# Three bf16 parts in place of two fp32r parts for the scores of an attention kernel, with the orders of all engines laid anew

## The chip, the cores and the metric

The kernel runs on all 8 cores of one Trainium2 chip. Each core computes 4 of the 32 sequences on its own; no data pass between cores. The metric is the device time of the slowest core in microseconds. A core has five engines with a queue each: TensorE (PE; its weight loads are listed apart as PEld), VectorE (DVE), ScalarE (ACT), GpSimd (POOL) and SyncE (SP), which here only issues DMA transfers. An engine takes its instructions in the order in which the program lists them; semaphores order the engines against one another.

## The reference, cut to what matters

For x of shape (32, 256, 128) a causal linear attention with a residual and a layer norm comes first; its result then goes through the part that the change touches, softmax attention with 16 heads of 8 values, and through a mixture of 8 experts of which 2 are taken:

```python
q_in = rope(x);  q = (q_in @ Wq.T + bq);  k = (q_in @ Wk.T + bk);  v = x @ Wv.T + bv
scores = einsum('bqhd,bkhd->bhqk', q, k) * scale          # causal
attn = softmax(scores);  ctx = einsum('bhqk,bkhd->bqhd', attn, v)
x1 = layer_norm(x + ctx @ out_proj_w.T + out_proj_b)
gates = softmax(x1 @ gate_w.T + gate_b);  top 2 of 8 experts
out = layer_norm(x + layer_norm(x1 + moe))
```

## The kernel before

One core holds 4 batches of 256 tokens (two tiles of 128). A first stage computes the linear attention for two pairs of batches (functions whose names begin with `lin_`, then `statistics0`, `moments0`, `root0`, `norm0`, `rotary`). Then every batch b goes through these steps, and the batches overlap:

- PE turns the normed input (`inputs`), ACT copies it out of PSUM (L965), PE forms queries and keys (`queries_keys`, L558). ACT writes their high part (`high_parts`, L975), DVE the rest (`low_parts`, L1349), both as fp32r, into `hl`, 128 partitions by 4 by 256.
- SP copies these rows from SBUF to SBUF into a stack `qk_st` (`stack_rows`, L410 and L413): three transfers of 256 KB, each into 8 partitions four apart, for the pairs high and high, high and low, low and high. A product over the partitions of the stack then sums the three products of a score.
- `a_unit(b, c, n)` forms scores with the queries on the partitions, for a group c of 4 heads. Part n = 0 is one bf16 mask product of 512 columns (L588) and four products of 128 columns (L591); parts 1 and 2 have two products of 256 columns (L596) and a mask product of 256 (L599). DVE takes the maximum of each bank (`maxima`, L1363, 128x512). There are 12 such units in a batch, in three banks.
- After every 6 units PE turns the maxima (`maxima_turned`, L613), ACT copies their high part (`maxima_high`, L992), DVE forms the rest (`maxima_low`, L1370), and SP puts both into two more rows of the stack (`maxima_rows`, L419), against rows of -1 on the side of the keys.
- `b_unit(b, c, n)` forms the scores once more, now with the keys on the partitions and less the maximum: n = 0 and 1 are two products of 256 columns (L634), n = 2 four of 128 columns (L639). ACT takes the exponential (`exps`, L1008), POOL clears what lies above the diagonal (`causal`, L1778), PE weighs the values (`weighted`, L655 and L657).
- Then the output projection, the norms, the gate, the experts and the store (`by_token` to `norm3`).

There is no planner in the code: at the end of each engine's block stands a written list of calls, and that list is the order on that engine. SP's list is its queue of transfers too. All DMA but one transfer is issued by SP.

Of the kernel before, what the change touches and what calls it, by code (L numbers as in the profile page):

```python
# [30 lines left out]
P = 128  # L31
# [22 lines left out]
ROWS_HI, ROWS_MID, ROWS_LO = 0, 64, 33  # L54
ROW_STEP = 4
ROW_MAX = 126
NSTACK = 3
# [37 lines left out]
def build(nc, xt_d, x_d, pack_d, eb_d, out_d):  # L95
# [3 lines left out]
    with ExitStack() as ctx:  # L99
# [57 lines left out]
        hl = ring("hl", 2, [P, 4, T], F32R)  # L157
        qk_st = ring("qk_st", 3, [P, H, 2, T], F32R)
# [22 lines left out]
        m_hl = ring("m_hl", 2, [HH, 2, T], F32R)  # L181
# [126 lines left out]
        hi_ready = signal("hi_ready")  # L308
        lo_ready = signal("lo_ready")
# [4 lines left out]
        a_used = signal("a_used", UNITS)  # L314
        mT_ready = signal("mT_ready", 2)
        mhi_ready = signal("mhi_ready", 2)
        mlo_ready = signal("mlo_ready", 2)
        m_landed = [signal(f"m_landed{h}", 2, 16) for h in range(2)]
# [61 lines left out]
        def _(sp):  # L380
# [14 lines left out]
            def stack_rows(b):  # L395
# [11 lines left out]
                rows = [qk_st[i][row:row + ROW_STEP * (HD - 1) + 1:ROW_STEP, :, :, :].rearrange("d h n t -> d (h n t)").bitcast(F32)  # L407
                        for row in (ROWS_HI, ROWS_MID, ROWS_LO)]

                sp.dma_start(rows[0], hl[k][:, 0:3:2, :].bitcast(F32)).then_inc(stack_landed[b].sem, 16)  # L410
                sp.wait_ge(lo_ready.sem, lo_ready.at(b))
                for dst, parts in ((rows[1], slice(0, 4, 3)), (rows[2], slice(1, 3))):
                    sp.dma_start(dst, hl[k][:, parts, :].bitcast(F32)).then_inc(stack_landed[b].sem, 16)  # L413

            def maxima_rows(b, hf):

                sp.wait_ge(mlo_ready.sem, mlo_ready.at(b, hf + 1))
                for r in range(2):
                    sp.dma_start(q_st[b % 3][ROW_MAX + r:ROW_MAX + r + 1, hf * HH:(hf + 1) * HH, :].bitcast(F32),  # L419
                                 m_hl[hf][:, r, :].bitcast(F32)).then_inc(m_landed[hf].sem, 16)  # L420
# [6 lines left out]
            features(1)  # L427
            inputs(1)
            section(1)
            inputs(0)  # L430
            section(2)
            section(3)
            stack_rows(0)
            stack_rows(1)
            maxima_rows(0, 0)
            maxima_rows(0, 1)
            expert_bias()
# [16 lines left out]
        def _(pe):  # L454
# [86 lines left out]
            def inputs(b):  # L541
# [3 lines left out]
                if b == 1:  # L545
                    pe.wait_ge(v_stored.sem, v_stored.at(0))
                elif b > 1:
                    pe.wait_ge(mlo_ready.sem, mlo_ready.at(b - 2))
# [13 lines left out]
            def values(b):  # L562
                pe.wait_ge(lo_ready.sem, lo_ready.at(b))
# [39 lines left out]
            def maxima_turned(b, hf):  # L603

                pe.wait_ge(a_used.sem, a_used.at(b, HALF * (hf + 1)))
                if hf == 1:
                    pe.wait_ge(mlo_ready.sem, mlo_ready.at(b, 1))
                elif b + 1 < NB:
                    pe.wait_ge(v_stored.sem, v_stored.at(b + 1))
                else:  # L610
                    pe.wait_ge(mlo_ready.sem, mlo_ready.at(b - 1))
                for t in range(NT):
                    last = nc.tensor.transpose(MA[0:HH, t * P:(t + 1) * P], mx[b % 2][:, t, hf * HH:(hf + 1) * HH],  # L613
                                               ident)
                last.then_inc(mT_ready.sem, 1)

            def b_unit(b, c, n):
# [13 lines left out]
                if n < 2:  # L631
                    for g in (2 * n, 2 * n + 1):
                        h = G * c + g
                        last = mm(bank_[:, (g % 2) * T:(g % 2 + 1) * T], k_st[i][:, h, 0:P],  # L634
                                  q_st[i][:, h, :], start=True, stop=True)
                else:
                    for g in range(G):
                        h = G * c + g
                        last = mm(bank_[:, g * P:(g + 1) * P], k_st[i][:, h, P:T],  # L639
                                  q_st[i][:, h, P:T], start=True, stop=True)  # L640
# [91 lines left out]
            lin_values(0)  # L732
            lin_output(0)
            first_warm(9)
# [1237 lines left out]
```

## Time and profile before

| what | value |
|---|---|
| time, median of 3 runs | 141.27 us (141.21 to 141.55) |
| time of the profiled execution | 141.38 us |
| span of its slowest core (core 4) | 139.8 us (1.6 us lie around it) |
| spans of the 8 cores | 137.2 to 139.8 us |
| busy in the span: PE, DVE, ACT, POOL | 110.5, 98.7, 71.0, 69.2 us |
| mean granted TensorE clock, core 4 | 0.955 |

The profile is of one execution. The table gives sums over the span. A timeline lists an engine's instructions with their start; neighbours with the same line are merged into one row, whose time reaches from the first start to the last end. Matmuls overlap in the array, so the step from one to the next is shorter than the duration of one. A table of stretches gives each engine's busy time between two moments.

### The profile page before, as it was taken

Reading aid. Unit: us, or ns where it says so; the run is one execution under the profiler, and the core shown is the slowest. Engines: PE = TensorE matmul, PEld = TensorE weight load, DVE = VectorE, ACT = ScalarE, POOL = GpSimd, SP = SyncE. Lnnn points to the kernel's source line nnn. Section 1 sums busy time; section 2 is a strip of 40 time slices with the busy share of each in tenths; the row PEclk is TensorE's granted clock in tenths of the full one; section 3 lists DMA queues with packets and bytes.
Section 4 is the critical chain, followed back from the end, with each engine's and each line's share of the span. In section 5 each row is a group of like instructions: output and inputs, shape, how many; then the busy total and the mean of one; then the engine's idle time right before and its main releaser. Section 6 shows DMA issues by size and latency. Waiting matters only on the chain.

```text
span 139.8 us, 3445 instructions; the slowest of 8 cores (137.2 to 139.8 us)
## 1 busy us (share of the span) xinstructions
PE 110.5 (79%) x943; PEld 90.3 (65%) x953; DVE 98.7 (71%) x317; ACT 71.0 (51%) x181; POOL 69.2 (49%) x79
## 2 busy tenths in 40 slices
PE   0197948966989999999999999999987895987000
PEld 0064627644868887798787968989767794667000
DVE  3924687454999568558985696884876686887981
ACT  4043514342115876967575636567769757436050
POOL 7999100601995688333261964363858934233000
PEclk9999995999999999999999999999999999999655
DMA  1997100053500033000510000000000010000102
GB/s 38 272 270 250 46 0 7 8 142 93 178 34 4 9 92 142 2 7 13 165 57 0 12 0 0 5 7 2 2 5 0 0 42 5 0 0 0 40 0 77
DMA packets 5940, 7.08 MB, mean 51 GB/s; under 512 B 417, under 2 KB 4769, under 8 KB 5922
## 3 DMA queue, kind: packets, MB, share of 16 engines
q1 hardware_dynamic: 5778, 6.77, 16.0%
q10 hardware_dynamic: 144, 0.10, 0.5%
q8 instruction: 8, 0.13, 0.4%
q14 instruction: 10, 0.08, 0.2%
HBM read 3.07 MB, written 0.52 MB: 26 GB/s over the span
## 4 chain that ended last, share of the span: by engine, by line
PE 50%; DVE 22%; issue 12%; DMA 8%; ACT 4%; DVEq 1%; POOL 1%; SPq 0%; ACTq 0%; POOLq 0%
PE bank L634 5%; PE bank L591 5%; PE bank L655 5%; PE bank L596 5%; DMA qk_st<-hl 4%; PE bank L639 4%; DMA pack<-params 4%; DVE mx L1363 3%; PE bank L477 3%; PE bank L724 3%; DVE x_in L1474 2%; PE bank L558 2%; DVE st L1280 2%; PE bank L599 2%; PE bank L696 2%
## 5 line engine op out<-in xcount | busy, mean ns | idle before, releaser
L1363 DVE TENSOR_REDUCE mx<-bank 128x2 f32<-128x512 f32 (+1 forms) x48 | 30.5, 680 | 4.9 <-PE bank L591 2.6
L1008 ACT ACTIVATE shared<-bank 128x512 f32<-128x512 f32 x48 | 27.1, 596 | 13.4 <-PE bank L639 5.8
L1778 POOL TENSOR_SCALAR_AFFINE_SELECT shared<-shared 128x1024 f32<-128x1024 f32 x16 | 17.4, 1092 | 16.5 <-ACT shared L1008 16.5
L724 PE MATMUL bank<-w_hl,x_hl 128*128 128x256 f32 x96 | 15.6, 280 | 0.0
L596 PE MATMUL bank<-qk_st 126*128 126x256 f32 x64 | 13.8, 310 | 0.3 <-DVE mx L1363 0.3
L634 PE MATMUL bank<-qk_st 128*128 128x256 f32 x64 | 13.6, 312 | 0.0
L724 PEld LDWEIGHTS bank<-w_hl,x_hl 128*128 128x128 f32 x96 | 13.6, 188 | 0.0
L1065 ACT ACTIVATE ve<-mv,eps_tile 128x2 f32<-128x2 f32 x16 | 4.7, 295 | 14.6 <-DVE mv L1286 14.6
L591 PE MATMUL bank<-qk_st 126*128 126x128 f32 x64 | 12.0, 309 | 0.0
L655 PE MATMUL bank<-shared,v_aug 128*32 128x256 f32 x128 | 10.6, 390 | 0.7 <-POOL shared L1778 0.7
L1760 POOL MEMSET qk_st<- 128x4096 f32 x3 | 10.5, 3512 | 0.4 <-POOLq L1966 0.4
L1789 POOL TENSOR_TENSOR rot_c<-xh,pack 128x256 f32<-128x256 f32 x3 | 1.9, 634 | 17.3 <-DVE xh L1297 17.3
L596 PEld LDWEIGHTS bank<-qk_st 126*128 126x128 f32 x64 | 9.8, 191 | 1.0 <-issue 0.9
L722 PE MATMUL bank<-eb_st,ones_r 128*128 128x256 f32 x32 | 9.8, 307 | 0.7 <-DVE x_in L1474 0.7
L634 PEld LDWEIGHTS bank<-qk_st 128*128 128x128 f32 x64 | 9.3, 190 | 1.3 <-issue 1.2
L639 PE MATMUL bank<-qk_st 128*128 128x128 f32 x64 | 10.1, 280 | 0.0
L591 PEld LDWEIGHTS bank<-qk_st 126*128 126x128 f32 x64 | 9.7, 192 | 0.5
L1474 DVE SCALAR_TENSOR_TENSOR x_in<-bank,gate,x_in 128x128 f32<-128x128 f32 x32 | 8.9, 343 | 1.6 <-PE bank L724 1.5
L477 PE MATMUL bank<-shared,pack 128*64 128x256 f32 x16 | 3.9, 639 | 6.5 <-DMA pack<-params 6.5
L599 PE MATMUL bank<-above_b,ident_b 128*128 128x256 bf16 x32 | 9.1, 284 | 0.0
L639 PEld LDWEIGHTS bank<-qk_st 128*128 128x128 f32 x64 | 8.6, 192 | 0.2
L1349 DVE SCALAR_TENSOR_TENSOR hl<-bank,pack,hl 128x256 fp32r<-128x256 f32 x8 | 3.5, 480 | 5.4 <-ACT hl L975 5.4
(144 smaller groups left out, 254.1 us busy)
## 6 DMA issues: line engine op xcount, KB each, us to landing
qk_st<-hl SPq DMA_DIRECT2D x12, 256.0 KB
pack<-params SPq DMA_DIRECT2D x1, 780.0 KB, 11.8
pack<-params SPq DMA_DIRECT2D x1, 705.0 KB, 10.9
shared<-xt SPq DMA_DIRECT2D x2, 256.0 KB, 5.1
x_in<-x SPq DMA_DIRECT2D x2, 256.0 KB, 7.7
out<-u_lin SPq DMA_DIRECT2D x4, 128.0 KB, 1.9
pack<-params SPq DMA_DIRECT2D x1, 385.0 KB, 7.2
qk_st<-m_hl SPq DMA_DIRECT2D x16, 8.0 KB
```

What stands on the lines that cost most here:

```text
L591: last = mm(bank_[:, g * P:(g + 1) * P], q_st[i][0:ROW_MAX, h, 0:P], k_st[i][0:ROW_MAX, h, 0:P], start=False, stop=g == G - 1)
L596: mm(bank_[:, (g % 2) * T:(g % 2 + 1) * T], q_st[i][0:ROW_MAX, h, P:T], k_st[i][0:ROW_MAX, h, :], start=g % 2 == 0, stop=False)
L599: last = mm(own, ident_b[:, :], above_b[:, 0:2 * P].rearrange("p (g x) -> p g x", g=2), start=False, stop=True)
L634: last = mm(bank_[:, (g % 2) * T:(g % 2 + 1) * T], k_st[i][:, h, 0:P], q_st[i][:, h, :], start=True, stop=True)
L639: last = mm(bank_[:, g * P:(g + 1) * P], k_st[i][:, h, P:T], q_st[i][:, h, P:T], start=True, stop=True)
L655: mm(PV[rows, col:col + T], v_aug[b % 3][:, 0, h, :], probs[c % 2][:, 0:3:2, g, :], start=True, stop=False)
L724: last = mm(dst, x1_hl[b % 2][:, part, t * P:(t + 1) * P], w_hl[:, w_part, cols], start=False, stop=(part, w_part) == (0, 1))
L1008: run(dst, src, ACT.Exp, scale=SCALE).then_inc(b_used.sem, 1)
L1363: vec.tensor_reduce(dst, query_bank(b, slot)[:, :].rearrange("p (g x) -> p g x", g=heads), AX.X, ALU.max).then_inc(a_used.sem, 1)
L1474: vec.scalar_tensor_tensor(acc[:, t, k % 2, :], expert_bank(b, ep)[:, t * EW + i * D:t * EW + (i + 1) * D], gate[:, t, 2 * ep + i:2 * ep + ...
L1760: gp.memset(k_st[i][:, :, :].bitcast(F32), -1.0).then_inc(k_st_set.sem, 1)
L1778: gp.affine_select(out=blocks, in_=blocks, compare_op=ALU.is_ge, fill=0.0, base=0, pattern=[[0, 2 * G], [1, P]], channel_multiplier=-1).th ...
```

## The change

Queries and keys are split into three bf16 parts (high, middle, low) in place of two fp32r parts, and so are the maxima. The stack `qk_st` becomes bf16, half as large, and has six groups of 8 rows (all products of parts but middle and low, low and middle, low and low) in place of three, and three rows of maxima in place of two. So its four kinds of matmul (L591, L596, L634, L639) become bf16 with 125 or 128 rows. ACT has a new step, the middle part of 512 columns. DVE forms first an fp32 rest (as `low_parts` before), then the low part from two SBUF tiles. The maxima are split by four small DVE instructions before they are turned, and ACT copies all three parts at once. SP issues six transfers of 128 KB in place of three of 256 KB for a stack, and three rows in place of two for each half of the maxima. `values` and the waits on the maxima hang on the new semaphores. The lists of all five engines are laid anew.

```diff
-ROWS_HI, ROWS_MID, ROWS_LO = 0, 64, 33
+HIGH, MIDDLE, LOW = range(3)
+PAIRS = ((HIGH, HIGH, 0), (HIGH, MIDDLE, 64), (MIDDLE, HIGH, 1), (MIDDLE, MIDDLE, 65), (HIGH, LOW, 2), (LOW, HIGH, 66))
-ROW_MAX = 126
-NSTACK = 3
+ROW_MAX = 125
+ROW_END = ROW_MAX + 3
+NSTACK = len(PAIRS)
...
-        hl = ring("hl", 2, [P, 4, T], F32R)
-        qk_st = ring("qk_st", 3, [P, H, 2, T], F32R)
+        parts = ring("parts", 2, [P, 6, T], BF16)
+        rest = sb("rest", [P, 2, T])
+        qk_st = ring("qk_st", 3, [P, H, 2, T], BF16)
...
-                sp.dma_start(rows[0], hl[k][:, 0:3:2, :].bitcast(F32)).then_inc(stack_landed[b].sem, 16)
-                sp.wait_ge(lo_ready.sem, lo_ready.at(b))
-                for dst, parts in ((rows[1], slice(0, 4, 3)), (rows[2], slice(1, 3))):
-                    sp.dma_start(dst, hl[k][:, parts, :].bitcast(F32)).then_inc(stack_landed[b].sem, 16)
+                for n, (qp, kp, row) in enumerate(PAIRS):
+                    if n == 1:
+                        sp.wait_ge(mid_ready.sem, mid_ready.at(b))
+                    elif n == 4:
+                        sp.wait_ge(lo_ready.sem, lo_ready.at(b))
+                    dst = qk_st[i][row:row + ROW_STEP * (HD - 1) + 1:ROW_STEP, :, :, :].rearrange("d h n t -> d (h n t)")
+                    sp.dma_start(dst, parts[k][:, qp:kp + 4:kp + 3 - qp, :]).then_inc(stack_landed[b].sem, 16)
...
-                pe.wait_ge(a_used.sem, a_used.at(b, HALF * (hf + 1)))
+                pe.wait_ge(m_low_ready.sem, m_low_ready.at(b, hf + 1))
...
+            def middle_parts(b):
+                act.wait_ge(rest_ready.sem, rest_ready.at(b))
+                run(parts[b % 2][:, MIDDLE:MIDDLE + 4:3, :], rest[:, :, :], ACT.Copy).then_inc(mid_ready.sem, 1)
...
-                run(m_hl[hf][:, 0, :], MA[0:HH, 0:T], ACT.Copy).then_inc(mhi_ready.sem, 1)
+                run(m_rows[hf][:, :], MA[0:3 * HH, 0:T], ACT.Copy).then_inc(mT_copied.sem, 1)
...
+                    last = vec.scalar_tensor_tensor(rest[:, n, :], MA[:, n * T:(n + 1) * T], cut["b_qk"][:, n:n + 1],
+                                                    parts[b % 2][:, 3 * n + HIGH, :], ALU.add, ALU.subtract)
...
             def low_parts(b):
+                dve.wait_ge(mid_ready.sem, mid_ready.at(b))
+                vec.tensor_tensor(parts[b % 2][:, LOW:LOW + 4:3, :], rest[:, :, :],
+                                  parts[b % 2][:, MIDDLE:MIDDLE + 4:3, :], ALU.subtract).then_inc(lo_ready.sem, 1)
...
+            def maxima_parts(b, hf):
+                vec.tensor_copy(part[:, :, HIGH, :], m).then_inc(m_high_ready.sem, 1)
+            def maxima_rest(b, hf):
+                vec.tensor_tensor(m_rest[:, :, :], m, part[:, :, HIGH, :], ALU.subtract).then_inc(m_rest_ready.sem, 1)
+                dve.wait_ge(m_rest_ready.sem, m_rest_ready.at(b, hf + 1))
+                vec.tensor_copy(part[:, :, MIDDLE, :], m_rest[:, :, :]).then_inc(m_middle_ready.sem, 1)
             def maxima_low(b, hf):
-                vec.tensor_tensor(m_hl[hf][:, 1, :], MA[0:HH, 0:T], m_hl[hf][:, 0, :].bitcast(F32),
-                                  ALU.subtract).then_inc(mlo_ready.sem, 1)
+                vec.tensor_tensor(part[:, :, LOW, :], m_rest[:, :, :], part[:, :, MIDDLE, :],
+                                  ALU.subtract).then_inc(m_low_ready.sem, 1)
```

Of the lists, the beginnings on SP, PE and ACT, and the two halves of the first batch's maxima on DVE:

```diff
 SP:   features(0) features(1)
-      inputs(1) section(1) inputs(0) section(2) section(3) stack_rows(0) stack_rows(1)
+      section(1) section(2) inputs(0) section(3) inputs(1) stack_rows(0) stack_rows(1) expert_bias()
 PE:
-      lin_output(0) first_warm(9) lin_scores(1) inputs(0) value_bias_turned() lin_keys(1) first_warm(2) queries_keys(0)
+      value_bias_turned() lin_output(0) lin_keys(1) first_warm(9) lin_scores(1) inputs(0) first_warm(2) queries_keys(0)
...
-      a_unit(1, 0, 1) maxima_turned(0, 1) a_unit(1, 0, 2) a_unit(1, 1, 0) b_unit(0, 0, 0)
+      a_unit(1, 0, 1) a_unit(1, 0, 2) maxima_turned(0, 1) b_unit(0, 0, 0)
 ACT:
-      lin_v(0) keys_by_token(0) lin_v(1) feature_parts(1) lin_o(0) mask()
+      lin_v(0) mask() keys_by_token(0) feature_parts(1) lin_v(1) lin_o(0)
 DVE:
-      key_sums(1) denominator_terms(1) norm0(0)
+      norm0(0) ... denominator_terms(1) rest_parts(0) low_parts(0)
...
-      maxima(0, 5) maxima(0, 6) maxima(0, 7) maxima_low(0, 0)
+      maxima(0, 5) maxima_parts(0, 0) maxima_rest(0, 0) moments0(3) maxima_low(0, 0) maxima(0, 6)
-      maxima(0, 11) maxima(1, 0) statistics0(3) moments0(3) maxima_low(0, 1)
+      maxima(0, 11) maxima_parts(0, 1) maxima_rest(0, 1) maxima_low(0, 1) maxima(1, 0)
```

## Rows read from the trace of the kernel before

**Rows 1.** Stretches of core 4: start:end, length, busy per engine, clock, DMA share, GB/s.

```profile
4.00:6.00 2.00, 0.00 (x0) 0.00 (x0) 2.00 (x1) 0.00 (x0) 2.00 (x2) 1.00 1.01 302
...
34.00:40.75 6.75, 6.18 (x47) 5.25 (x47) 6.10 (x12) 0.76 (x2) 6.27 (x6) 1.00 0.38 115
...
43.80:97.00 53.20, 52.66 (x524) 45.01 (x530) 38.62 (x95) 35.74 (x79) 26.84 (x31) 1.00 0.11 34
...
97.00:110.00 13.00, 11.32 (x106) 9.85 (x105) 9.46 (x40) 9.78 (x27) 9.35 (x14) 1.00 0.01 3
```

**Rows 2.** The chain that ended last, 25 to 45 us: start, length, what.

```profile
25.74 0.48 ACT hl L975
...
27.96 5.53 DMA qk_st<-hl
...
33.83 0.38 PE bank L588
...
42.65 0.38 PE bank L613 x2
...
44.00 0.52 PE bank L634 x4
```

**Rows 3.** Timeline of PE around 16, 45 and 53 us: start, length, line, shapes, count.

```profile
16.44 1.89 PE L461 MATMUL bank<-above_b,ident_b 128*128 128x512 bf16 x8
...
45.13 0.64 PE L639 MATMUL bank<-qk_st 128*128 128x128 f32 x4
45.62 0.47 PE L634 MATMUL bank<-qk_st 128*128 128x256 f32 x2
45.93 0.43 PE L596 MATMUL bank<-qk_st 126*128 126x256 f32 x2
46.20 0.28 PE L599 MATMUL bank<-above_b,ident_b 128*128 128x256 bf16 x1
...
53.00 0.39 PE L588 MATMUL bank<-above_b,ident_b 128*128 128x512 bf16 x1
...
53.62 0.46 PE L634 MATMUL bank<-qk_st 128*128 128x256 f32 x2
```

**Rows 4.** Groups by line and shape: xcount | busy us, mean ns | idle before.

```profile
L639 PEld LDWEIGHTS bank<-qk_st 128*128 128x128 f32 x64 | 8.6, 192 | 0.2
...
L599 PEld LDWEIGHTS bank<-above_b,ident_b 128*128 128x128 bf16 x32 | 3.1, 97 | 1.4
...
L1349 DVE SCALAR_TENSOR_TENSOR hl<-bank,pack,hl 128x256 fp32r<-128x256 f32 x8 | 3.5, 480 | 5.4 <-ACT hl L975 5.4
...
L1370 DVE TENSOR_TENSOR m_hl<-bank,m_hl 8x256 fp32r<-8x256 f32 x8 | 3.2, 405 | 2.6 <-ACT m_hl L992 2.6
...
L1265 DVE TENSOR_TENSOR shared<-bank,pack 128x384 f32<-128x384 f32 x4 | 2.0, 552 | 2.3 <-PE bank L494 2.2
```

**Rows 5.** Timeline of DVE and POOL around 80 us.

```profile
79.30 2.38 POOL L1828 TENSOR_TENSOR w_hl<-pack,w_hl 128x1024 fp32r<-128x1024 f32 x1
...
80.69 1.01 DVE L1427 TENSOR_TENSOR lgd<-lg,top 128x16 f32<-128x16 f32 x1
```

**Rows 6.** One line's durations in ns: least, median, most.

```profile
L1427 DVE TENSOR_TENSOR lgd<-lg,top x4: 165/348/1009, 80.7 to 125.5; 128x16 f32<-128x16 f32 x4
```

**Rows 7.** SP's first issue of the third stack, then stretches of 1 us.

```profile
48.41 0.68 SPq L410 DMA_DIRECT2D qk_st<-hl  x1
...
50.00:51.00 1.00, 1.00 (x11) 0.95 (x10) 1.00 (x2) 1.00 (x3) 1.00 (x2) 1.00 0.43 43
...
52.00:53.00 1.00, 1.00 (x20) 0.55 (x18) 0.41 (x2) 0.38 (x2) 0.86 (x1) 1.00 0.54 189
```

**Rows 8.** Timeline of ACT and PE in the first stage, 22 to 25 us.

```profile
22.54 0.60 ACT L965 ACTIVATE xqT<-bank 128x512 f32<-128x512 f32 x1 [3.73 <-PE bank L552]
...
23.73 1.54 PE L558 MATMUL bank<-xqT,pack 128*128 128x256 f32 x4
```

**Rows 9.** The page, part 6: a parameter transfer, KB, us from issue to landing.

```profile
pack<-params SPq DMA_DIRECT2D x1, 705.0 KB, 10.9
```

More of the change, by code:

```diff
@@ L427, in _ @@
             features(1)
+            section(1)
+            section(2)
+            inputs(0)
+            section(3)
             inputs(1)
[L429 to L432, printed above, removed]
             stack_rows(0)
             stack_rows(1)
+            expert_bias()
             maxima_rows(0, 0)
             maxima_rows(0, 1)
-            expert_bias()
             stack_rows(2)
@@ L752, in _ @@
             a_unit(0, 1, 1)
-            values(1)
             a_unit(0, 1, 2)
@@ L794, in _ @@
             maxima_turned(1, 1)
+            weighted(0, 3)
+            inputs(3)
             a_unit(2, 0, 0)
+            b_unit(1, 0, 0)
+            by_token(0, 0)
+            b_unit(1, 0, 1)
+            by_token(0, 1)
             a_unit(2, 0, 1)
-            b_unit(1, 0, 0)
-            b_unit(1, 0, 1)
-            weighted(0, 3)
+            queries_keys(3)
             a_unit(2, 0, 2)
-            inputs(3)
             b_unit(1, 0, 2)
+            context_turned(0)
+            a_unit(2, 1, 0)
@@ L819, in _ @@
             a_unit(2, 2, 0)
+            values(3)
+            b_unit(1, 2, 0)
+            weighted(1, 0)
+            b_unit(1, 2, 1)
+            a_unit(2, 2, 1)
+            weighted(1, 1)
+            maxima_turned(2, 0)
+            b_unit(1, 2, 2)
+            a_unit(2, 2, 2)
             b_unit(1, 3, 0)
+            a_unit(2, 3, 0)
+            a_unit(2, 3, 1)
             b_unit(1, 3, 1)
-            maxima_turned(2, 0)
-            weighted(1, 1)
-            a_unit(2, 2, 1)
-            a_unit(2, 2, 2)
@@ L864, in _ @@
+            maxima_turned(3, 0)
+            b_unit(2, 3, 0)
             a_unit(3, 2, 2)
             a_unit(3, 3, 0)
+            experts(0, 2)
+            b_unit(2, 3, 1)
+            b_unit(2, 3, 2)
+            a_unit(3, 3, 1)
+            a_unit(3, 3, 2)
+            x1_turned(1)
+            experts(0, 3)
             weighted(2, 2)
@@ L974, in high_parts @@
                 for n in range(2):
-                    last = run(hl[b % 2][:, 2 * n, :], MA[:, n * T:(n + 1) * T], ACT.Identity,
+                    last = run(parts[b % 2][:, 3 * n + HIGH, :], MA[:, n * T:(n + 1) * T], ACT.Identity,
                                bias=cut["b_qk"][:, n:n + 1])
                 last.then_inc(hi_ready.sem, 1)
+            def middle_parts(b):
+                act.wait_ge(rest_ready.sem, rest_ready.at(b))
+                run(parts[b % 2][:, MIDDLE:MIDDLE + 4:3, :], rest[:, :, :], ACT.Copy).then_inc(mid_ready.sem, 1)
             def values(b):
@@ L1600, in _ @@
             maxima(0, 5)
+            maxima_parts(0, 0)
+            maxima_rest(0, 0)
+            moments0(3)
+            maxima_low(0, 0)
             maxima(0, 6)
             maxima(0, 7)
-            maxima_low(0, 0)
             maxima(0, 8)
@@ L1607, in _ @@
             maxima(0, 11)
+            maxima_parts(0, 1)
+            maxima_rest(0, 1)
+            maxima_low(0, 1)
             maxima(1, 0)
-            statistics0(3)
-            moments0(3)
-            maxima_low(0, 1)
             maxima(1, 1)
+            maxima(1, 2)
             norm0(3)
-            maxima(1, 2)
             maxima(1, 3)
             maxima(1, 4)
-            low_parts(2)
             maxima(1, 5)
+            maxima_parts(1, 0)
+            rest_parts(2)
+            maxima_rest(1, 0)
             maxima(1, 6)
             maxima(1, 7)
+            maxima(1, 8)
+            low_parts(2)
             maxima_low(1, 0)
-            maxima(1, 8)
             maxima(1, 9)
@@ L1664, in _ @@
             combine(0, 0)
+            maxima(3, 4)
+            maxima(3, 5)
+            residual(1)
+            maxima_parts(3, 0)
+            statistics1(1)
+            maxima_rest(3, 0)
+            moments1(1)
             maxima_low(3, 0)
```

382 lines of the change are left out of this document (190 added, 192 removed).

## The prediction, made before the changed kernel was run

> **What bounds the kernel now.** I read the page's busy sums first (they stand in the table above): PE leads, DVE is not far behind, and neither fills the span. The sums hide stages, so the table of stretches came next. From 43.8 to 97.0 us PE is busy 52.66 of 53.20 us at full granted clock, DVE only 38.62 and ACT 35.74: there PE alone sets the pace [rows 1]. From 34.0 to 40.75 it is DVE, 6.10 of 6.75 [rows 1], since the first batch has only score banks to reduce. After 97 no engine is full (PE 11.32 of 13.00) [rows 1]; the end is a chain of small steps of the last batches. Before 34 the chain of waits shows one path: queries and keys, their high part (25.74 us), the transfer of the stack (27.96 us, 5.53 long), the first score product (33.83) [rows 2]. So a matmul made cheaper pays between 43.8 and 97 and nearly nowhere else, while the new vector steps cost most between 34 and 44, and new steps ahead of the stack cost all they take before 34.
>
> **PE, matmuls in bf16.** Four products of 128 columns in a b unit take 45.62 - 45.13 = 0.49 us, 0.12 each; the next two of 256 columns take 45.93 - 45.62 = 0.31 [rows 3]. The n = 0 part of an a unit takes 53.62 - 53.00 = 0.62 for 512 mask columns and four of 128 [rows 3]. Pure streaming is cheaper: eight bf16 products of 512 columns take 1.89, with some 0.39 for a single one, so (1.89 - 0.39)/7 = 0.214 each, 0.054 per 128 columns [rows 3]. So products of 128 columns are held by the weight load, which lasts 192 ns on these tiles against 97 ns for a bf16 one [rows 4]. The price of a 128-column bf16 product with its own weights isn't shown. Its bounds are 0.054 (streaming) and 0.097 (the load not overlapped at all); I take 0.07, nearer the streaming end, as the fp32r step of 0.12 is already 0.07 under its load of 0.192.
>
> The gain of a unit is then: b with n = 2, 0.49 - 4 x 0.07 = 0.21 (0.10 to 0.27); a with n = 0, 0.62 - 0.214 - 0.28 = 0.13 (0.02 to 0.19); b with n < 2, 0.31 - 2 x 0.107 = 0.10 at most, nothing at least, I take 0.06. An a unit with n > 0 gains nothing: two of 256 take 46.20 - 45.93 = 0.27 at best [rows 3], about streaming. From 43.8 to 97 there are 52/4 = 13 b units with n = 2, 26 with n < 2 and some 11 a units with n = 0, so 2.7 + 1.6 + 1.4 = 5.7 us; bounds 1.5 and 8.2. Turning the maxima stays two products of 128 columns.
>
> The Trainium skill (TensorE: Matmul & The Clock Gate, Back-to-back issue gap) gives about 81 ns for a 128-column product with its weight load in a stream. By it the 5.7 would be an estimated 4.6; the trace of before has no such stream.
>
> **DVE, the parts.** The rest costs what `low_parts` costs now (2 x 0.48 [rows 4]). New is the low part over 512 columns: 128x384 takes 0.55 [rows 4], so by about 1 ns per column some 0.68 us per batch. Each half of the maxima gets four instructions on 128x16, at 0.165 and more each [rows 6], and three hand-overs within DVE of 0.1 to 0.2 each, about 1.2 us, in place of one of 0.405 [rows 4]: 0.8 more, eight times. From 43.8 to 97 lie six halves and two batches: 6 x 0.8 + 2 x 0.8 = 6.4 us with hand-overs. DVE's floor there goes from 38.6 to 45.0 us.
>
> **The middle stage.** PE's floor becomes 52.7 - 5.7 = 47.0 us, DVE's 45.0. Before, PE ran full because DVE had 14 us of slack; with 2 us it can't follow every bank at once, and both have three score banks between them. I charge 2.5 us for that (0 to 5). So 53.2 becomes about 47.0 + 0.5 + 2.5 = 50.0: **-3.2** (-7.7 to +1). Off the path here: ACT's middle part (0.60 as 128x512 [rows 8], twice) beside 17 us of idle ACT time; POOL's memsets, halved in size.
>
> **The stage of the first maxima (34 to 44 us).** DVE is full, so 2 x 0.8 lie on the path. The new order moves one batch-0 step (`moments0(3)`, two short instructions that overlap in part, 0.25 by the least length in [rows 6]) into it. Before, PE waited for the last maximum to turn it at 42.65 and began b units at 44.00 [rows 2]. Now `maxima_turned(0, 1)` stands ahead of the first b unit and waits for the low part of the second half, behind all that DVE has added: 1.85 later, less 0.4 for an a unit that PE has done meanwhile and 0.4 of waits that go: **+1.0** (0.3 to 2).
>
> **The front (to 34 us).** Three parts. (a) The order: `queries_keys(0)` had its input at 23.14 (22.54 + 0.60) but began at 23.73 behind other PE work [rows 8], now moved behind it: -0.55. (b) ACT's `mask` moves ahead of `keys_by_token(0)` and waits for a parameter section of 705 KB that took 10.9 us from issue [rows 9]; two other transfers of 256 KB each are no longer in front of it. If it lands by 12 us the cost is about 0.2, if at 14 it is about 1.5; I take 0.4. (c) The stack. Before, the third issue begins 1.8 us behind the high part (about 26.2) and the stack lands at 33.5, 7.3 behind it [rows 2]. Bytes start to move some 2.4 us behind the first issue (48.41, and 43 GB/s in the stretch 50 to 51) and then run at about 189 GB/s [rows 7], 4.1 us for 768 KB. Now: rest 2 x 0.48 less some overlap, middle 0.60 and two hand-overs make 1.7; five issues of 0.68 [rows 7] follow, the last one begins 1.7 + 4 x 0.68 = 4.4 behind the high part; 2.4 to its first byte and 0.7 for 128 KB make 7.5. By bytes alone it is 1.7 + 2.4 + 640/189 = 7.5. So +0.2. The low part lies beside three issues. Sum: -0.55 + 0.4 + 0.2 = **0** as far as this can tell (-0.8 to +1.5).
>
> **The end (after 97 us).** Three b units with n = 2 and six others: 3 x 0.21 + 6 x 0.06 = 1.0 of PE time, where PE mostly waits; no new DVE step lies there. **-0.5** (-1.2 to +0.5). SP's other queue: one more issue (0.68) for each half of the maxima, and `expert_bias` moved ahead of the maxima; the b units of later batches come several us after the maxima, which hides both, and costs 0.68 where it doesn't. `values` waits for the rest as it did for the low part: nothing.
>
> **Sum.** 0 + 1.0 - 3.2 - 0.5 = -2.7 against 141.38, the profiled execution (span 139.8 and 1.6 around): 138.7. The median lies 0.1 under that execution, so **138.6**.
>
> **The rivals.**
> (1) The transfers pay by the piece, not by the byte. The pieces fall from 1 KB to 512 bytes and their number doubles. For it: 189 GB/s [rows 7] is well below the 302 of larger pieces at the start [rows 1]. Against it: the DMA share is 0.54 in the steady stretch [rows 7], what half of the 16 engines kept full would show, and 8 partitions are written. Price: 768 KB take 8.2 in place of 4.1 us, so 4.1 at the front and some 1 at the third stack: 143.5, slower. It decides once a stack takes over 2.9 us more than the byte rule gives. Chance 0.13.
> (2) DVE becomes the bound through POOL. One tiny DVE instruction with two SBUF inputs took 1.01 us and ended at 81.70, with a POOL instruction that ended at 81.68 [rows 5]; of its four runs the median is 0.348 and the least 0.165 [rows 6]. The old steps read PSUM and one SBUF tile; the new low part and two of the four small ones read two SBUF tiles, and the copies may wait too. With 0.348 - 0.165 = 0.18 on each of the four, a half costs 0.7 more, which is 4.2 for the six halves in the middle: DVE's floor 49.2 passes PE's 47.0, and with the coupling the stage takes 53; the first maxima pay 1.4 more: 143, slower. Chance 0.13. The Trainium skill (SBUF — State Buffer, Who interferes with whom) states an exclusive lock between such Vector instructions and GpSimd's. The row at 80.69 agrees [rows 5].
> (3) bf16 weight loads overlap no better, 0.097 per product: PE gains 1.5, the coupling is 0.5, so -0.5 in the middle: 141.1, no change. Chance 0.12.
> (4) All gains come: PE 8.2, coupling 0.5, front -0.8, first maxima +0.3, end -1.2: 132.5 to 134.5. Chance 0.10.
> (5) PE waits at `maxima_turned` for DVE's chain of four in each of the six later halves, 0.5 us each with no cover, as each product now waits for the last part and not for the last maximum: 3 more, 141.6, no change. Chance 0.07.
>
> **How the numbers follow.** Forecast 0.45 (135.5 to 140.8 by the bounds of the coupling and of the matmul step), the rivals 0.13, 0.13, 0.12, 0.10 and 0.07. The range that leaves out 2 in 10 reaches from 134.3 to 143.2. A measurement tells about 0.3% (0.4 us) from no change: faster is 0.45 + 0.10 and some 0.05 of (3), 0.60; same is 0.05 of (3) and of (5) each, 0.10; slower is (1), (2) and what is left of (3) and (5), 0.30.
>
> **What would show it.** Right: four 128-column products in 0.25 to 0.32 us; the middle stage 3 to 4 us shorter with DVE over 85% busy; b units starting about 1 us later than 44.0; the first score product within 1 us of 33.8. Wrong: score products waiting for a stack after 35 (1); small DVE instructions of over 0.3 us beside POOL (2); unchanged steps (3). A granted clock below 1.00 in the middle would spoil the sum altogether.

## The result and the profile after

The changed kernel takes 146.78 us (median of four runs, 145.40 to 147.12) beside 141.41 for the kernel before on the same chip: a ratio of 1.035 (95% interval 1.030 to 1.039), **slower**. The forecast was 138.6, and the range ended at 143.2. The ratios here leave out executions that fell into a second, slower state; of the stage rows further down, those of two runs (POOL as memsets; by ACT, two parts) come from profiles in that state. The profiled execution took 146.51 us, with a span of 145.0 on core 5, the slowest; the other spans are 141.8 to 143.0.

Four moments on each core show where the time went: the start of the first high part, of the first score product, of the first b unit, and of the last logits product. The three stages between them, as medians over the 8 cores:

| kernel | high part to first score product | to first b unit | to last logits product |
|---|---|---|---|
| before | 8.6 us | 10.0 us | 80.6 us |
| after | 10.0 us | 10.9 us | 82.2 us |

What lies ahead of these stages and behind them stays within 0.4 us. Core 3 (spans 137.8 and 141.8) shows the median case, so most rows below are its rows. Core 5, the slowest, is 1.3 us above the median in the first stage, where its granted clock was 0.73 (25 to 30 us) and 0.59 (30 to 35) and core 3 had 1.00, and 1.3 above it in the last.

The stretches of core 3 after the change answer to [rows 1] (start:end, length, busy per engine and instructions, clock, DMA share, GB/s):

```profile
34.00:41.00 7.00, 4.73 (x37) 2.48 (x35) 6.69 (x16) 0.88 (x3) 4.07 (x4) 1.00 0.34 94
...
44.00:97.00 53.00, 46.13 (x493) 34.70 (x496) 45.71 (x111) 34.74 (x73) 26.39 (x30) 0.97 0.12 33
97.00:110.00 13.00, 11.71 (x137) 8.86 (x128) 8.91 (x42) 10.75 (x29) 7.52 (x12) 1.00 0.01 3
```

PE, which was full from 43.8 to 97, is now busy 46.13 of 53.00 us. DVE has risen from 38.62 to 45.71. So neither engine fills the stage, and yet it isn't shorter. The waits of PE on core 3 (total us, times, longest) name the place:

```profile
PE bank L626 <- DVE m_parts L1406: 7.6, 6, 2.0
...
PE bank L601 <- DVE mx L1385: 0.9, 2, 0.6
...
PE bank L601 <- DMA qk_st<-parts: 0.4, 1, 0.4
```

L626 is the turning of the maxima, L1406 the last of DVE's four small steps. Over the 8 cores this wait is 6.7 to 7.7 us; the corresponding one before was 0.5 (one wait at L613 on core 3). On core 3 two of the six (1.66 and 0.73 us) end ahead of the first b unit, four (0.65, 1.96, 1.17 and 1.39) behind it; at the last two turnings PE does not wait. Waits for score banks (L601) and for the stack are small.

The matmuls did what was asked of them. The timeline of PE on core 5 answers to [rows 3]:

```profile
49.45 0.38 PE L601 MATMUL bank<-above_b,ident_b 128*128 128x512 bf16 x1
49.67 0.39 PE L604 MATMUL bank<-qk_st 125*128 125x128 bf16 x4
49.90 0.38 PE L647 MATMUL bank<-qk_st 128*128 128x256 bf16 x2
50.12 0.39 PE L652 MATMUL bank<-qk_st 128*128 128x128 bf16 x4
50.34 0.38 PE L609 MATMUL bank<-qk_st 125*128 125x256 bf16 x2
```

Each row is 512 columns, and each begins 0.22 to 0.23 us behind the one before, whether it is one product or four: 0.055 us for 128 columns. A b unit with n = 2 fell from 0.49 to 0.22 us.

What ends late is DVE's chain. Its timeline with POOL's and PE's on core 5 (start, length, line; in brackets the idle time ahead):

```profile
78.20 1.09 POOL L1834 TENSOR_SCALAR_AFFINE_SELECT shared<-shared 128x1024 f32<-128x1024 f32 x1 [0.93 <-ACT shared L1025]
78.51 0.82 DVE L1394 CAST m_parts<-mx 128x16 bf16<-128x16 f32 x1 [0.17 <-DVE mx L1385]
...
79.24 0.41 DVE L1443 TENSOR_TENSOR x_hl<-bank,x_hl 128x256 fp32r<-128x256 f32 x1
79.26 2.35 POOL L1884 TENSOR_TENSOR w_hl<-pack,w_hl 128x1024 fp32r<-128x1024 f32 x1
79.57 2.07 DVE L1399 TENSOR_TENSOR m_rest<-mx,m_parts 128x16 f32<-128x16 f32 x1
...
81.75 0.17 DVE L1401 CAST m_parts<-m_rest 128x16 bf16<-128x16 f32 x1
82.03 0.17 DVE L1406 TENSOR_TENSOR m_parts<-m_rest,m_parts 128x16 bf16<-128x16 f32 x1
...
82.45 0.37 PE L626 MATMUL bank<-ident_b,m_parts 128*24 128x128 bf16 x2 [1.39 <-DVE m_parts L1406]
```

Undisturbed, each small step takes 0.17 us. Here the cast ends 0.04 us behind one POOL instruction and the rest 0.03 behind the next, the picture of [rows 5]. From 78.51 to 82.20 the four steps and one other take 3.7 us, and PE stands in front of them with b units and a units queued behind. Other chains are long by DVE's own list: that of the first half of batch 1 lasts 5.9 us on core 3 (47.96 to 53.83), with `rest_parts`, three maxima and `low_parts` between its steps; PE comes there late and waits 0.65. The longest wait, 1.96, stands behind a chain of 1.7 us with no other step in it, in which the rest took 0.87 us.

### The profile page after: what moved, and what is told of

Read it like the earlier page. It is cut to its first block, busy times and chain, and to the rows that moved or that the text cites. A ratio compares the mean times of both kernels' runs of the same rounds, so it can differ in the third digit from the quotient of the medians.

```text
span 145.0 us, 3542 instructions; the slowest of 8 cores (141.8 to 145.0 us)
## 1 busy us (share of the span) xinstructions
PE 107.5 (74%) x953; PEld 78.5 (54%) x953; DVE 107.1 (74%) x345; ACT 74.2 (51%) x185; POOL 61.5 (42%) x79
## 4 chain that ended last, share of the span: by engine, by line
PE 35%; DVE 31%; issue 19%; ACT 5%; DMA 4%; DVEq 2%; POOL 1%; ACTq 0%; POOLq 0%
DVE mx L1385 6%; DMA pack<-params 4%; DVE st L1301 3%; DVE m_rest L1399 3%; PE bank L609 3%; PE bank L647 3%; PE bank L668 3%; PE bank L737 2%; DVE x_in L1510 2%; PE bank L490 2%; PE bank L571 2%; PE bank L542 2%; DVE mv L1307 2%; PE bank L612 1%; PE bank L709 1%
## 5 line engine op out<-in xcount | busy, mean ns | idle before, releaser
L609 PE MATMUL bank<-qk_st 125*128 125x256 bf16 x64 | 12.3, 276 | 0.3
L647 PE MATMUL bank<-qk_st 128*128 128x256 bf16 x64 | 12.2, 285 | 0.2 <-ACT shared L1025 0.2
L1070 ACT ACTIVATE shared<-bank,gate 128x128 f32<-128x128 f32 x24 | 6.9, 372 | 2.3 <-PE bank L737 2.0
L626 PE MATMUL bank<-ident_b,m_parts 128*24 128x128 bf16 x16 | 2.3, 226 | 7.4 <-DVE m_parts L1406 7.2
L1009 ACT ACTIVATE m_rows<-bank 24x256 bf16<-24x256 f32 x8 | 3.0, 373 | 8.6 <-PE bank L626 8.4
L601 PE MATMUL bank<-above_b,ident_b 128*128 128x512 bf16 x16 | 6.4, 398 | 1.3 <-DVE mx L1385 0.9
L670 PE MATMUL bank<-shared,v_aug 128*32 128x128 f32 x128 | 7.1, 282 | 0.0
L647 PEld LDWEIGHTS bank<-qk_st 128*128 128x128 bf16 x64 | 5.4, 102 | 2.4 <-issue 1.8
L735 PEld LDWEIGHTS bank<-eb_st,ones_r 128*128 128x128 f32 x32 | 6.0, 188 | 1.3 <-issue 1.1
L609 PEld LDWEIGHTS bank<-qk_st 125*128 125x128 bf16 x64 | 5.3, 99 | 2.5 <-issue 1.3
## 6 DMA issues: line engine op xcount, KB each, us to landing
x_in<-x SPq DMA_DIRECT2D x2, 256.0 KB, 10.9
```

The lines of the kernel that those rows point to most:

```text
L609: mm(bank_[:, (g % 2) * T:(g % 2 + 1) * T], q_st[i][0:ROW_MAX, h, P:T], k_st[i][0:ROW_MAX, h, :], start=g % 2 == 0, stop=False)
L647: last = mm(bank_[:, (g % 2) * T:(g % 2 + 1) * T], k_st[i][0:ROW_END, h, 0:P], q_st[i][0:ROW_END, h, :], start=True, stop=True)
L670: last = mm(PV[rows, col + P:col + T], v_aug[b % 3][:, 1, h, :], probs[c % 2][:, 1, g, :], start=False, stop=True)
L735: mm(dst, ones_r[:, 0:P], eb_st[:, cols], start=True, stop=False)
L1070: last = run(gated[:, 2 * n + i, t, :], expert_bank(b, ep)[:, t * EW + i * D:t * EW + (i + 1) * D], ACT.Copy, scale=gate[:, t, 2 * ep + i: ...
```

## The experiments

Four theories stood at the start. **A**: DVE's split of the maxima costs the time, as a chain in front of PE, as load on DVE, or both. **B**: PE's idle time lets its granted clock fall, and that costs time of its own. **C**: the new orders are worse. **D**: the six transfers make the front longer. The table has the three stages of each run's profile (medians of 8 cores) and the ratio to the kernel before, measured on the same chip.

| run | to first score product | to first b unit | to last logits | ratio (95%) |
|---|---|---|---|---|
| after | 10.0 | 10.9 | 82.2 | 1.035 (1.030 to 1.039) |
| high part only | 10.0 | 9.6 | 76.0 | 0.978 (0.970 to 0.986) |
| split set aside | 10.2 | 10.0 | 80.0 | 1.004 (0.999 to 1.009) |
| turned later | 9.8 | 10.6 | 81.0 | 1.016 (1.009 to 1.024) |
| POOL as memsets | 10.6 | 10.7 | 79.4 | 1.002 (0.998 to 1.007) |
| set aside and memsets | 10.4 | 10.0 | 77.2 | 0.985 (0.976 to 0.995) |
| waits filled | 9.8 | 11.3 | 82.7 | 1.034 (1.026 to 1.042) |
| old orders | 10.5 | 17.1 | 91.2 | 1.140 (1.128 to 1.153) |
| maxima by ACT alone | 9.8 | 8.8 | 74.8 | 0.962 (0.953 to 0.972) |
| the same, old orders | 10.6 | 11.4 | 79.8 | 1.026 (1.016 to 1.036) |
| before, high part only | 8.5 | 9.6 | 80.7 | 1.007 (1.003 to 1.012) |
| by ACT, three transfers | 9.2 | 9.2 | 74.8 | 0.961 (0.953 to 0.968) |
| by ACT, two parts | 9.2 | 8.8 | 75.5 | 0.952 (0.943 to 0.961) |

**High part only.** Three of the four small steps go. The maximum is subtracted from all scores of a query alike, so any value near it serves the softmax.

```diff
-                pe.wait_ge(m_low_ready.sem, m_low_ready.at(b, hf + 1))
+                pe.wait_ge(m_high_ready.sem, m_high_ready.at(b, hf + 1))
 DVE: maxima_parts(b, hf)
-     maxima_rest(b, hf) maxima_low(b, hf)
```

> Only the high part of the maxima is formed (one vector instruction of the four per half); the middle and low rows are zero, still turned, copied and sent, and PE waits for the high part. All lists stay. Theory A (DVE and its chain of four in front of the turned maxima set the pace of the middle): some 1.3 us of instructions and 0.3 us of hand-overs leave each half, about 9 us of DVE time in the middle, the waits of PE at the turned maxima (7 us for the eight) go nearly away, and the time falls to 137 to 140 us. Theory C (the new orders cost the time): 145 to 146.5 us, and PE waits at the same places for something else. Theory D (the six transfers and the longer front cost it): 144 to 145.5 us, the front unchanged.

The ratio falls from 1.035 to 0.978: with queries and keys still in three parts, the kernel is faster than before. The wait at L626 shrinks to 0.7 us on core 3. This is theory A, and C and D can't hold for the sum.

**Split set aside.** It parts the chain from the load: DVE does all four steps, PE waits for the first.

```diff
-                pe.wait_ge(m_low_ready.sem, m_low_ready.at(b, hf + 1))
+                pe.wait_ge(m_high_ready.sem, m_high_ready.at(b, hf + 1))
-                vec.tensor_copy(part[:, :, MIDDLE, :], m_rest[:, :, :]).then_inc(m_middle_ready.sem, 1)
+                vec.tensor_copy(m_aside[hf][:, :, MIDDLE, :], m_rest[:, :, :]).then_inc(m_middle_ready.sem, 1)
```

> All four vector instructions on the maxima stay in their places, but the middle and low parts go to a tile that nothing reads; PE waits for the high part alone, as in the run with the high part only. So DVE's load is that of the changed kernel and only the chain in front of PE is short. If the chain is what costs (PE stands in order behind DVE's last small step): 138.5 to 141 us, middle 60 to 62 us. If DVE's load is what costs: 143.5 to 146 us, middle 64 to 66 us.

1.004 lies between the two values expected: both are true. The chain in front of PE is worth 0.031 of the time (1.035 less 1.004), about 4.3 us, the load on DVE 0.026 (1.004 less 0.978), about 3.7. The chain's share holds a cost of the clock: from 46 to 97 us the granted clock falls on all eight cores of the changed kernel and on none here (what that costs is under "Waits filled"). The stretch from 44 to 97 us on core 3:

```profile
44.00:97.00 53.00, 47.50 (x526) 34.94 (x524) 47.56 (x120) 35.81 (x78) 27.36 (x31) 1.00 0.12 33
```

DVE is busy 47.56, and PE's waits now stand at the score banks, 3.3 us at the first product of an a unit (six times, at most 0.7):

```profile
PE bank L602 <- DVE mx L1388: 3.3, 6, 0.7
...
PE bank L627 <- DVE m_parts L1397: 1.1, 2, 0.8
```

**Turned later.** If the chain costs by where PE meets it, a shift by one or two calls in PE's list should give most of it back.

```diff
 PE:
-      maxima_turned(1, 0) a_unit(1, 3, 1) b_unit(0, 3, 1)
+      a_unit(1, 3, 1) b_unit(0, 3, 1) maxima_turned(1, 0)
...
-      maxima_turned(2, 1) weighted(1, 3) b_unit(2, 0, 1)
+      weighted(1, 3) b_unit(2, 0, 1) maxima_turned(2, 1)
```

> All steps of the changed kernel; on PE each of the eight turnings of the maxima stands one or two calls later in the list, behind work that needs nothing of DVE's chain (0.2 to 1.2 us of products each, some 4.5 us in all); all other lists stay. If the order in which PE meets the chain is what the chain costs: the 7 us of waits there fall by 2 to 4 us and the time to 143 to 145 us, near the 142.4 of the run with the chain taken off. If the waits only move to the next place where PE needs DVE or a later b unit: 146 to 147.5 us.

The wait falls from 7.6 to 1.7 us on core 3, and 0.018 of the time comes back, some 2.6 us of the chain's 4.3:

```profile
PE bank L626 <- DVE m_parts L1406: 1.7, 3, 0.9
```

So some 2.6 of the chain's 4.3 us (1.4 to 3.8 by the intervals) hung on where PE meets it. That includes the clock, which from 46 to 97 us now falls on two cores (2 and 7) and not on eight. The load stays.

**POOL as memsets, with the whole chain and with the split set aside.** Both test whether the small steps are long because of POOL. The low part of the expert weights, the biases and the affine step behind the first norm are left out of the result.

```diff
-                gp.tensor_tensor(w_hl[:, 1, :], w_expert, w_hl[:, 0, :].bitcast(F32),
-                                 ALU.subtract).then_inc(w_lo_set.sem, 1)
+                gp.memset(w_hl[:, 1, :].bitcast(F32), 0.0).then_inc(w_lo_set.sem, 1)
...
-                gp.tensor_tensor(xb_ln2[b][:, :, :], xh[b][:, :, :], over_tiles("ln2_b"),
-                                 ALU.add).then_inc(xb_ready.sem, 1)
+                gp.memset(xb_ln2[b][:, :, :], 0.0).then_inc(xb_ready.sem, 1)
```

> The low part of the expert weights, the inputs with their biases and the affine step behind the first norm, all two-input instructions on POOL, become memsets of zero, so these values are left out of the result; all else stays. Theory A with contention (the small vector instructions are long because they wait for POOL): the rest of the maxima falls from a mean of 0.59 to 0.25 us or less, the casts from 0.35 to 0.2, DVE gets back some 5 us in the middle and the time is 142 to 144 us. Theory A without contention (the number of instructions and hand-overs is what costs): means within 0.05 us of the old ones, 145.5 to 146.8 us. Theories C and D: 145.5 to 146.8 us.

> The run with the middle and low parts of the maxima set aside, and POOL's low expert weights, biases and affine step as memsets (left out of the result). The load of the small vector instructions is left and POOL's two-input work beside them is gone. If POOL's work makes most of that load (2.08 us for one 128x16 instruction): first b unit to last logits 76.5 to 78 us against 80.0, time 138.5 to 140.5 us. If the number of instructions does: 79 to 80 us, 141.5 to 142.5 us.

Durations (ns; least, median, most) on core 3, first with the split set aside, then with POOL's memsets as well:

```profile
L1402 DVE TENSOR_TENSOR m_rest<-mx,m_parts x8: 161/288/2082, 39.8 to 95.8; 128x16 f32<-128x16 f32 x8
```

```profile
L1402 DVE TENSOR_TENSOR m_rest<-mx,m_parts x8: 157/174/871, 38.1 to 90.7; 128x16 f32<-128x16 f32 x8
L1404 DVE CAST m_aside<-m_rest x8: 175/176/1060, 38.3 to 90.9; 128x16 bf16<-128x16 f32 x8
```

The rest's median falls to the undisturbed value, and its longest from 2.08 to 0.87. With the split set aside, 1.004 becomes 0.985, so POOL makes 0.019, some 2.6 of the load's 3.7 us. The memsets also shorten POOL's own steps (the low expert weights from 2.36 to 0.97 us), and no run parts that from the shorter vector steps. With the whole chain, 1.035 becomes 1.002: PE's waits of 1.17 and 1.39 us on core 3 are gone, and the longest stays at 1.95, where the rest still takes 0.87 us. Durations near 1 us remain, the cast's 1.06 among them; the memsets left POOL's `affine_select` as it was. The Trainium skill (SBUF — State Buffer, Who interferes with whom) states that a vector instruction with two SBUF inputs contends with a GpSimd instruction that reads SBUF, and that casts can enter a mode that contends too. The rows at 79.57 and 78.51 agree.

**Waits filled.** Theory B. On core 3 the clock fell behind the second long wait (idle 1.96 us, ending at 58.43). The two stretches there:

```profile
57.00:59.00 2.00, 0.57 (x6) 0.38 (x10) 1.62 (x4) 1.39 (x3) 0.59 (x1) 0.92 0.03 8
59.00:62.00 3.00, 3.00 (x26) 2.07 (x19) 0.56 (x1) 1.42 (x3) 0.00 (x0) 0.50 0.01 3
```

PE was busy 0.57 of 2.00 us, then worked three full us at a granted clock of 0.50 (1.2 of 2.4 GHz), and DVE had almost nothing to do (0.56).

```diff
+                for _ in range(5):
+                    mm(MA[:, :], ident_b[:, :], above_b[:, :], start=True, stop=True)
+                pe.wait_ge(m_low_ready.sem, m_low_ready.at(b, hf + 1))
```

> In the changed kernel, PE fills each of the eight waits ahead of the turned maxima with five bf16 products of 512 columns (1.1 us at full clock) whose result the turned maxima overwrite. If the fall of the granted clock behind these waits costs time of its own: clock 1.00 from 44 to 105 us on all cores and 1 to 2 us less, 144.5 to 145.8 us. If the clock comes back by itself at little cost: 146.3 to 148 us, as some fillers outlast the wait.

The clock stays at 1.00 from 44 to 97 us:

```profile
44.00:97.00 53.00, 50.73 (x517) 36.01 (x515) 46.30 (x113) 34.51 (x72) 26.37 (x30) 1.00 0.13 33
```

The time doesn't follow: 1.034 against 1.035, the last stage 82.7 against 82.2. But that does not make the low clock free. The fourth and the fifth turning of the maxima, first in the changed kernel on core 3, where the clock fell between them, and on core 2, where it didn't, then with the fillers on core 3:

```profile
58.43 0.27 PE L626 MATMUL bank<-ident_b,m_parts 128*24 128x128 bf16 x2 [1.96 <-DVE m_parts L1406]
72.73 0.27 PE L626 MATMUL bank<-ident_b,m_parts 128*24 128x128 bf16 x2 [1.17 <-DVE m_parts L1406]
```

```profile
58.90 0.27 PE L626 MATMUL bank<-ident_b,m_parts 128*24 128x128 bf16 x2 [1.95 <-DVE m_parts L1406]
71.61 0.27 PE L626 MATMUL bank<-ident_b,m_parts 128*24 128x128 bf16 x2 [1.17 <-DVE m_parts L1406]
```

```profile
60.14 0.27 PE L628 MATMUL bank<-ident_b,m_parts 128*24 128x128 bf16 x2 [0.66 <-DVE m_parts L1408]
72.80 0.28 PE L628 MATMUL bank<-ident_b,m_parts 128*24 128x128 bf16 x2
```

That is 14.30 us with the low clock, 12.71 without, 12.66 with fillers. In the changed kernel the five cores with a low clock there (0, 3, 4, 5, 6) take 14.22 to 14.33, the other three 12.71 or 12.72, with the same two waits. So the fall cost some 1.5 us. DVE had little to do there because it waited for PE: it stood idle for 2.64 us ahead of its next maximum on core 3, for 1.12 on core 2. The fillers win this back and lose it where PE had not waited: on core 3 the time from the sixth turning to the seventh grows from 10.93 to 11.94 us, from the seventh to the eighth from 8.43 to 9.19. Theory B holds for a part of the loss, and a filler that stands in every place, needed or not, is no cure. Of each expectation one half came true: the clock and the time won behind the wait of the first, the total and the fillers that outlast the wait of the second.

**Old orders.** Theory C, with all steps of the change; where an old list had no place for a new step, the split of the maxima stands right behind the sixth maximum.

```diff
 PE:
-      a_unit(1, 0, 1) a_unit(1, 0, 2) maxima_turned(0, 1) b_unit(0, 0, 0)
+      a_unit(1, 0, 1) maxima_turned(0, 1) a_unit(1, 0, 2) a_unit(1, 1, 0) b_unit(0, 0, 0)
```

> All steps of the changed kernel in the orders of the kernel before (the new steps beside the old ones they grew from, the split of the maxima right behind the sixth maximum). Theory C (orders): 139 to 142 us. Theory A: the same DVE work, so 146 to 149 us, the middle no shorter than 66 us on the slowest core. Theory D: the front from the high part to the first score product stays at 10 to 11.5 us.

The contrary of theory C: 1.140, far slower than any theory said. PE waits twice as long for the chain as in the new orders:

```profile
PE bank L626 <- DVE m_parts L1406: 15.6, 8, 3.7
```

**Maxima by ACT alone.** No vector step is left on the maxima; turned in fp32, copied once, one row sent.

```diff
-                run(m_rows[hf][:, :], MA[0:3 * HH, 0:T], ACT.Copy).then_inc(mT_copied.sem, 1)
+                run(m_rows[hf][:, :], MA[0:HH, 0:T], ACT.Copy).then_inc(mT_copied.sem, 1)
 DVE:
-     maxima_parts(b, hf) maxima_rest(b, hf) maxima_low(b, hf)
```

> The maxima are turned in fp32 as in the kernel before, ACT copies them once as one bf16 part, and one row goes to the stack: no vector step on the maxima at all, PE waits for the last maximum only. Queries and keys stay in three bf16 parts, all lists stay. Theory A: DVE in the middle falls to about 38 us, PE's own 47 us become the bound and the time is 135 to 138 us, below both kernels. Theory C: 143 to 146 us. Theory D: 142 to 145 us, since one transfer in place of three for a half helps SP a little.

0.962: faster than both kernels, about 5.3 us below the one before. The stretch from 44 to 97 us on core 3 is one that PE nearly fills, with 12 us of room on DVE:

```profile
44.00:97.00 53.00, 50.59 (x568) 38.91 (x567) 40.43 (x114) 39.53 (x88) 31.48 (x37) 1.00 0.12 33
```

**The same in the old orders.** Here the step that the old lists handle badly is gone, so the orders alone are compared.

```diff
 DVE:
-      norm0(0) rotary(0) lin_residual(1) statistics0(1) lin_mask(1) moments0(1) norm0(1) denominator_terms(1)
+      key_sums(1) denominator_terms(1) norm0(0) rotary(0) lin_mask(1) lin_residual(1) statistics0(1) moments0(1) norm0(1)
```

> The kernel in which only ACT touches the maxima, in the orders of the kernel before; its steps then are those of the kernel before but for the bf16 parts. If the orders are worth little where no chain of vector steps stands in front of PE: 135 to 138.5 us. If the new orders carry the gain by themselves: 140 to 145 us, with PE waiting for DVE or a stack in places that the new lists avoid.

1.026 against 0.962: the new lists are worth 9 us to the same steps. PE's first product of an a unit waits 2.5 us once, and the turned maxima wait for the last maximum (2.6 us in five waits):

```profile
PE bank L619 <- DVE mx L1378: 2.6, 5, 1.1
PE bank L594 <- DVE mx L1378: 2.5, 1, 2.5
```

The new steps were placed in the old lists by hand and not tuned there, so 9 us is an upper value.

**Before, high part only.** Is the gain one of bf16 or of the shorter maxima?

```diff
 DVE:
-     maxima_low(b, hf)
-                for r in range(2):
+                for r in range(1):
                     sp.dma_start(q_st[b % 3][ROW_MAX + r:ROW_MAX + r + 1, hf * HH:(hf + 1) * HH, :].bitcast(F32),
```

> The kernel before (fp32r) with the low part of the maxima left out: the vector step on them and the second row fall away, PE and SP wait for the high part; all else and all lists stay. If PE bounded the middle of the kernel before, as its 52.66 us busy of 53.20 say: 140.3 to 141.5 us against 141.4. If the maxima held it back: 138 to 140 us, and then the gain of the kernel whose maxima only ACT touches would not be that of bf16.

The last stage stays (80.7 against 80.6), and only the first maxima gain 0.4. The ratio of 1.007 is a little worse than expected; the stages don't show why, and that stays open. In fp32r PE bounds the middle, and a lighter DVE gives nothing.

**By ACT, three transfers.** Theory D, on the kernel whose middle is undisturbed.

```diff
-NSTACK = len(PAIRS)
+NSTACK = 3
```

> The kernel in which only ACT touches the maxima, with the first three of the six pairs sent (the other rows stay zero on the side of the queries, so their products are left out of the scores); the low part is still formed. If the front is longer because the sixth issue comes late (six of 0.64 us behind the high part), the first score product comes 1.5 to 2 us earlier, 8.0 to 8.5 us behind the high part as in the kernel before, and the time is 134.3 to 135.2 us. If the bytes, the middle part or something else on PE hold it: less than 0.5 us earlier, 136 us.

The first score product comes 0.6 us earlier (9.2 behind the high part, not 9.8), and the time stays (0.961 against 0.962): neither expectation, but near the second. What holds it at 9.2 is PE's own list; the timeline of PE on core 3 in the changed kernel, and then with three transfers:

```profile
32.02 0.68 PE L578 MATMUL bank<-pack,xqT 128*128 128x128 f32 x4 [0.90 <-DVE rest L1369]
...
33.10 0.38 PE L601 MATMUL bank<-above_b,ident_b 128*128 128x512 bf16 x1 [0.40 <-DMA qk_st<-parts]
```

```profile
31.03 0.68 PE L571 MATMUL bank<-pack,xqT 128*128 128x128 f32 x4 [0.91 <-DVE rest L1362]
31.55 0.38 PE L594 MATMUL bank<-above_b,ident_b 128*128 128x512 bf16 x1
```

The values of batch 1 (L578), which wait for DVE's rest of batch 1, were moved ahead of the first score product. With the full stack its rows land 0.4 us behind that.

**By ACT, two parts.** Queries and keys in high and middle parts, four pairs.

```diff
-NSTACK = len(PAIRS)
+NSTACK = 4
 DVE:
-     low_parts(b)
```

> The kernel in which only ACT touches the maxima, with queries and keys in two bf16 parts: no low part, four pairs sent (high and high, high and middle, middle and high, middle and middle). Theory A: DVE loses 0.9 us in each batch and SP two issues of 0.64; two of the four lie before the first score product or while DVE is full (35 to 45 us), so 1 to 2.5 us go: 134 to 135.5 us. If PE alone bounds what is left: 135.5 to 136.5 us with a front shorter by the two issues at most.

0.952 beside 0.962, with intervals that overlap. The front is as long as with three transfers, and the last stage 75.5 us (75.3 to 75.5 on every core, none with a lower clock in it), no shorter than 74.8: DVE's 0.9 us for a batch lay beside PE's work once PE was the bound, so the expected gain from DVE isn't there.

## Why the prediction was wrong

**Matmuls: within the bounds, near the upper end of the gain.** A 128-column bf16 product takes 0.055 us; I took 0.07 between 0.054 and 0.097. By the unit steps above (0.27 for a b unit with n = 2, some 0.09 with n < 2, 0.62 - 0.45 = 0.17 for an a unit with n = 0) the gain in the middle is 13 x 0.27 + 26 x 0.09 + 11 x 0.17 = 7.7 us, not 5.7. The Trainium skill's 81 ns (TensorE: Matmul & The Clock Gate, Back-to-back issue gap) is above the 55 ns that these rows show, and the measurement decides. Rival 3 is out.

**DVE's sum: right in its number, by luck in its parts.** I forecast 45.0 us in the middle, and DVE is busy 45.71. But my sum held hand-overs, in which DVE is not busy; in their place the small steps are long: in the middle on core 3, 21 of them are busy 9.86 us, where 0.165 each would be 3.5.

**The coupling: the step that failed.** I charged 2.5 us because DVE would have only 2 us of slack left, and put the handling of `maxima_turned` aside as rival 5, at 0.5 us for each of six later halves and a chance of 0.07. The mechanism of that rival is what happened: PE waits there 7.6 us in all on core 3, 5.2 of them at four of the six later halves and 2.4 in the stage of the first maxima. Three things were wrong. A half's chain was taken at 1.2 us from the least duration of one row; on core 3 the eight chains last 1.0 to 5.9 us, in part since POOL stretches the small steps, the mechanism of rival 2, in part since DVE's list puts other steps between them. I priced the two rivals as alternatives, each added alone to a forecast that gained, though both hang on the same four instructions: a step that POOL stretches is a step that PE waits for. By my own prices the two together would have been 146. And the clock that falls behind such waits had no price. The middle and the end became 1.6 us longer by the table, not 3.7 shorter.

**The stage of the first maxima: right.** +1.0 was forecast, +0.9 measured (10.0 to 10.9); with the split set aside it is 10.0. That DVE sets the pace there I read from 6.10 busy of 6.75 us, though PE (6.18) and POOL (6.27) are as busy in that row; what bears it out is the chain of waits of the kernel before, where DVE's maxima follow one another from 34.71 to 40.62 us on core 4.

**The front: missed.** 0 was forecast. From the high part to the first score product it is 1.4 us longer (8.6 to 10.0), and the high part isn't earlier (23.2 to 23.6 as medians), so the 0.55 from the order didn't come. I had read it on core 4 between 22 and 24 us, where the granted clock was 0.50; on cores 5 and 6 of the kernel before, at full clock, `queries_keys(0)` began 0.14 us behind its input, and on core 3 of the changed one it does so too. The stack was mis-sized: it lands 8.6 us behind the high part's end on core 3 and 9.0 on core 4, where I forecast 7.5. On core 3 the last of the six issues began 3.9 us behind that end (forecast 4.4), but its rows landed 4.7 us later (28.06 to 32.75) and not 3.1. Without the three later issues the first score product comes 0.6 us earlier; what is then left, 9.2 in place of 8.6, stands behind `values(1)`, a move on PE's list that I read past. Rival 1 is out: on these cores the stack takes 1.1 and 1.5 us more than the byte rule gives, not the 2.9 at which that rival was to decide.

**The orders: not priced.** I counted the new lists as -0.55 in the front and no more. On the steps of the ACT-only kernel they are worth up to 9 us: the gain of cheaper matmuls comes only in an order that keeps PE fed.

**The end: mixed into the middle.** From the first to the last b unit it is 4.4 us longer (62.0 to 66.4 on core 3), and from there to the last logits 2.6 shorter (18.5 to 15.9), since the new list puts more of the other products ahead of the last b unit. So the two terms are compared as a sum above.

**The clock.** It did fall below 1.00 in the middle, as I said would spoil the sum, and on all eight cores. On the five where it fell behind the fourth turning that cost some 1.5 us; on four (1, 2, 5 and 7) it fell between the sixth and the seventh, which then took 12.11 to 13.20 us and not 10.93. So each core lost 1.2 us or more. The fillers kept the clock up and cost as much themselves.

## What to carry to other kernels

Price an in-order engine's waits by what stands in front of the waiting instruction, not by busy sums: here neither engine was full and the stage got longer. A chain of tiny vector steps costs its hand-overs and the longest instruction of whatever engine contends with it, so either move the consumer a call or two later in its list (2.6 us here, the clock's share included) or remove the split (10 us in all, from 1.035 to 0.962, by asking which digits of the maxima the result needs at all). Rivals that hang on the same instructions add up; give their sum a chance of its own.

## What the runs showed of the hardware

- A bf16 product of 128 columns with its own weights costs no more than its share of a 512-column one (0.22 us for four, 0.22 for one of 512).
- A 128x16 vector instruction of 0.17 us took up to 2.07 us beside a POOL instruction of 2.35 us, and ended 0.03 us behind it. Casts with a single SBUF input were stretched as well (0.82 us beside an `affine_select` of 1.09).
- In one profile of the changed kernel, five cores ran PE at a granted clock of 0.50 (1.2 of 2.4 GHz) for a stretch behind a wait of 1.95 to 1.96 us, and three did not behind the same wait. From that turning of the maxima to the next the five took 14.22 to 14.33 us, the three 12.71 or 12.72.
